# Mixture-of-experts block with a linear recurrence: routed weights of six groups split by two transfers and a negation

### What does this kernel compute?

```
xn  = layernorm(x)
h_t = lambda * h_(t-1) + B xn_t ;  lru = Re(C h) + D * xn
rw  = top 8 of 64 experts out of the best 4 of 8 groups, normalised, times 2.5
ffn = sum_e rw[t,e] * (silu(xn Wg_e) * (xn Wu_e)) Wd_e  +  shared expert
out = x + lru + ffn
```

### What does the change do?

Groups 4 to 9 (`SUMMED_GROUPS`) are no longer loaded raw by SP and split by ACT and POOL. For each of them POOL issues a transfer from HBM straight into w_hi, which rounds to reduced float32 (`high_part`); ACT then writes the negative of w_hi into w_lo, 128x1536 at once (`negate`); and POOL issues a second transfer from HBM that adds the same weights to w_lo (`low_part`), which leaves weight minus high part. `wait_block_lo` waits for that second transfer. Since no raw copy of these groups is left, their downs are all split: the groups 4, 6 and 8 change from full to split. `W_RING` goes from 4 to 5 groups; early_up has five places in place of six. SP loads groups 0 to 3 and 10 alone.

```diff
-    FULL_GROUPS = (0, 1, 4, 6, 8, GROUPS - 1)
-    W_RING = 4
+    FULL_GROUPS = (0, 1, GROUPS - 1)
+    SUMMED_GROUPS = range(4, GROUPS - 1)
+    W_RING = 5
...
-        early_up = sb("early_up", [P, RING, T])
+        early_up = sb("early_up", [P, EARLY, T])
...
+        def group_parts(i, h):
+            return w_parts[h][:, i % W_RING, :, :].rearrange("p k w -> p (k w)")
+
+        def group_source(i):
+            return routed[i].rearrange("p k c m -> p (k c m)")
...
-        SLOT_OF = {9: 7, 10: 8, 8: 9, 11: 10, 12: 12, 13: 13, 14: 15} | {
-            b: (b // KINDS - 1) * GU + b % KINDS + (b // KINDS == GROUPS - 2)
-            for b in range(5 * KINDS, BLOCKS) if b % KINDS < 2 or b // KINDS not in FULL_GROUPS}
+        SLOT_OF = {9: 7, 10: 8, 8: 9, 11: 10, BLOCKS - 3: U - 10, BLOCKS - 2: U - 9}
+        HIGH_SLOT = {5: 4, 9: 5} | {GU * i - 12: i for i in SUMMED_GROUPS[2:]}
+        NEGATE_SLOT = {11: 4} | {GU * i - 6: i for i in SUMMED_GROUPS[1:]}
+        LOW_SLOT = {10: 4} | {GU * i - 7: i for i in SUMMED_GROUPS[1:]}
...
         def wait_block_lo(eng, b):
-            eng.wait_ge(w_lo_ready, BLOCK_ORDER.index(b) + 1)
+            if b // KINDS in SUMMED_GROUPS:
+                eng.wait_ge(low_summed[b // KINDS], 16)
+            else:
+                eng.wait_ge(w_lo_ready, BLOCK_ORDER.index(b) + 1)
...
-            for i in range(2, GROUPS):
-                if i >= RAW_RING:
-
-                    for kind in range(2):
-                        wait_block_lo(sp, (i - RAW_RING) * KINDS + kind)
-                    if i - RAW_RING in FULL_GROUPS:
-                        sp.wait_ge(y_done, last_unit(i - RAW_RING) + 1)
-                    else:
-                        wait_block_lo(sp, (i - RAW_RING) * KINDS + 2)
-                sp.dma_start(raw_w[:, i % RAW_RING, :, :],
-                             routed[i].rearrange("p k c m -> p k (c m)")).then_inc(raw_loaded[i], 16)
-                if i == 3:
-                    sp.dma_start(x_res[:, :], x_feat).then_inc(res_loaded, 16)
+            for i in RAW_GROUPS[2:RAW_RING]:
+                sp.dma_start(raw_w[:, i, :, :].rearrange("p k w -> p (k w)"), group_source(i)).then_inc(raw_loaded[i], 16)
+            sp.dma_start(x_res[:, :], x_feat).then_inc(res_loaded, 16)
+
+
+            for kind in range(2):
+                wait_block_lo(sp, kind)
+            sp.wait_ge(y_done, last_unit(0) + 1)
+            sp.dma_start(raw_w[:, 0, :, :].rearrange("p k w -> p (k w)"), group_source(GROUPS - 1)).then_inc(
+                raw_loaded[GROUPS - 1], 16)
...
+            def high_part(i):
+
+                if i >= W_RING:
+                    pool.wait_ge(y_done, last_unit(i - W_RING) + 1)
+                pool.dma_start(group_parts(i, 0), group_source(i)).then_inc(high_loaded[i], 16)
+
+            def low_part(i):
+
+                pool.wait_ge(negated, i - SUMMED_GROUPS[0] + 1)
+                pool.dma_start(group_parts(i, 1), group_source(i), accum_op=ALU.add).then_inc(low_summed[i], 16)
...
             for u in range(EARLY, U - GU):
+                if u in LOW_SLOT:
+                    low_part(LOW_SLOT[u])
+                if u in HIGH_SLOT:
+                    high_part(HIGH_SLOT[u])
                 if u in POOL_LO:
                     lo(u)
...
+            def negate(i):
+
+                act.wait_ge(high_loaded[i], 16)
+                act.activation(group_parts(i, 1), group_parts(i, 0).bitcast(F32), ACT.Copy, scale=-1.0).then_inc(
+                    negated, 1)
...
                 for b in head.get(u, []) + slot_blocks(u):
                     block_hi(b)
+                if u in NEGATE_SLOT:
+                    negate(NEGATE_SLOT[u])
```

More of the change, by code:

```diff
@@ L195, in build @@
         first_loaded, first_down_loaded = sem("first_loaded"), sem("first_down_loaded")
-        raw_loaded = [sem(f"raw_loaded{i}") for i in range(GROUPS)]
+        raw_loaded, high_loaded, low_summed = (
+            [sem(f"{s}{i}") for i in range(GROUPS)] for s in ("raw_loaded", "high_loaded", "low_summed"))
+        negated = sem("negated")
         stored = sem("stored")
@@ L236, in rows @@
             return P if u >= SC else SH
+        RAW_GROUPS = [i for i in range(GROUPS) if i not in SUMMED_GROUPS]
         def block_part(b, h):
@@ L244, in raw_block @@
             i, kind = divmod(b, KINDS)
-            return raw_w[:, i % RAW_RING, kind, :]
+            return raw_w[:, RAW_GROUPS.index(i) % RAW_RING, kind, :]
+        def group_parts(i, h):
+            return w_parts[h][:, i % W_RING, :, :].rearrange("p k w -> p (k w)")
+        def group_source(i):
+            return routed[i].rearrange("p k c m -> p (k c m)")
         def unit_weights(u, kind):
@@ L258, in full_down @@
             i, c = divmod(u - SC, GU)
-            return raw_w[:, i % RAW_RING, 2, c * P:(c + 1) * P]
+            return raw_block(i * KINDS + 2)[:, c * P:(c + 1) * P]
         def last_unit(i):
```

### What does the profiler show before the change?

How to read it: one execution, slowest core, us unless ns; L and a number is a source line. 1 busy time by engine, 2 the same in 40 slices (tenths; PEclk the granted TensorE clock), 3 DMA queues, 4 the chain that set the end, 5 groups by cost and what they waited for, 6 DMA issues and landing times.

```text
span 118.1 us, 1499 instructions; the slowest of 8 cores (116.7 to 118.1 us)
## 1 busy us (share of the span) xinstructions
PE 112.4 (95%) x444; PEld 79.3 (67%) x444; DVE 86.9 (74%) x170; ACT 63.6 (54%) x120; POOL 81.3 (69%) x81
## 2 busy tenths in 40 slices
PE   6999999999999999599999999999999899999990
PEld 2357688566577678388777587876688575788770
DVE  0676994899624679665776899999899579898522
ACT  4038998474153989609837741726763613752100
POOL 4256999999700789997999879870849996553000
PEclk9999999999999999999999999999999999999999
DMA  2999980000250089700000019400034000000002
GB/s 86 124 311 287 330 308 4 0 0 6 29 237 0 0 283 233 289 0 6 0 0 0 0 31 329 176 0 0 6 96 171 0 0 0 0 0 0 0 0 89
DMA packets 2842, 10.12 MB, mean 86 GB/s; under 512 B 315, under 2 KB 1043, under 8 KB 2835
## 3 DMA queue, kind: packets, MB, share of 16 engines
q1 hardware_dynamic: 2835, 10.04, 27.5%
HBM read 9.78 MB, written 0.26 MB: 85 GB/s over the span
## 4 chain that ended last, share of the span: by engine, by line
PE 78%; POOL 11%; issue 4%; DMA 3%; DVE 1%; ACT 1%; SPq 0%; POOLq 0%; DVEq 0%
PE p_y L950 17%; PE p_u L914 8%; PE p_u L916 8%; PE p_u L915 7%; PE p_g L916 6%; PE p_g L915 6%; PE p_g L914 6%; POOL w_lo L446 5%; POOL hid_lo L479 4%; PE p_y L914 3%; PE p_y L916 3%; DMA x_in<-x_tok 3%; PE p_y L915 3%; PE p_s L914 2%; PE p_s L916 2%
## 5 line engine op out<-in xcount | busy, mean ns | idle before, releaser
L446 POOL TENSOR_TENSOR w_lo<-raw_w,w_hi 128x512 fp32r<-128x512 f32 x28 | 37.3, 1349 | 1.7 <-ACT w_hi L554 1.7
L720 DVE TENSOR_TENSOR up_w<-p_u,weight_T 128x512 f32<-128x512 f32 x41 | 28.0, 684 | 14.2 <-PE p_u L916 12.2
L577 ACT ACTIVATE p_g<-p_g 128x512 f32<-128x512 f32 x34 | 19.9, 585 | 22.6 <-PE p_g L916 22.6
L479 POOL TENSOR_TENSOR hid_lo<-hid,hid_hi 128x512 fp32r<-128x512 f32 x13 | 17.1, 1318 | 18.4 <-ACT hid_hi L588 18.4
L950 PE MATMUL p_y<-hid,raw_w 128*128 128x512 f32 x44 | 22.1, 592 | 0.0
L554 ACT CAST w_hi<-raw_w 128x512 fp32r<-128x512 f32 x28 | 17.4, 620 | 5.7 <-DMA raw_w<-routed 5.7
L914 PE MATMUL p_g<-x_hi,w_hi 128*128 128x512 f32 x37 | 20.3, 548 | 0.0
L914 PE MATMUL p_u<-x_hi,w_hi 128*128 128x512 f32 x44 | 17.9, 407 | 1.7 <-POOL w_lo L446 1.7
L735 DVE TENSOR_TENSOR hid<-p_g,up_w 128x512 f32<-128x512 f32 x26 | 17.9, 688 | 1.3 <-DVE up_w L720 0.5
L916 PE MATMUL p_u<-x_lo,w_hi 128*128 128x512 f32 x44 | 17.4, 396 | 0.0
L915 PE MATMUL p_u<-x_hi,w_lo 128*128 128x512 f32 x44 | 17.3, 394 | 0.0
(11 more groups left out here) (168 smaller groups left out, 178.6 us busy)
## 6 DMA issues: line engine op xcount, KB each, us to landing
raw_w<-routed SPq DMA_DIRECT2D x10, 768.0 KB, 8.1
raw_w<-routed SPq DMA_DIRECT2D x1, 512.0 KB, 7.1
x_in<-x_tok SPq DMA_DIRECT2D x2, 128.0 KB, 3.2
raw_w<-routed SPq DMA_DIRECT2D x1, 256.0 KB, 8.7
raw_lru<-lru_mats SPq DMA_DIRECT2D x1, 256.0 KB, 8.8
x_res<-x_feat SPq DMA_DIRECT2D x1, 256.0 KB, 12.9
y_feat<-early_up SPq DMA_DIRECT2D x2, 128.0 KB, 1.8
small_in<-small SPq DMA_DIRECT2D x1, 242.0 KB, 5.4
```

The costliest lines, as they stand in the source:

```text
L446: pool.tensor_tensor(block_part(b, 1), raw_block(b), block_part(b, 0).bitcast(F32), ALU.subtract).then_inc(w_lo_ready, 1)
L479: pool.tensor_tensor(hid_parts[1][:, u % RING, :], hid[:, u % RING, :], hid_parts[0][:, u % RING, :].bitcast(F32), ALU.subtract).then_inc( ...
L577: act.activation(early_silus[u][0:rows(u), :] if u < EARLY else gate, gate, ACT.Silu).then_inc(silu_ready, 1)
L720: dve.tensor_tensor(up_w[:, u % UP_RING, :], banks[UP_BANK[u]][:, :], weight_T[:, :], ALU.mult).then_inc(up_ready, 1)
```

### How long did it take before?

| | us |
|---|---|
| median of 3 runs | 119.87 (119.69 to 120.03) |
| profiled execution | 119.88 |
| its span on the slowest core (core 2) | 118.1 |
| spans of the eight cores | 116.7 to 118.1 |
| granted TensorE clock, mean of each core | 0.999 to 1.000 |
| DMA, HBM read per core | 9.78 MB |

### What happened to the run time?

Change in run time: -2.7%.

The changed kernel takes **117.45 us** (median; 116.52 to 119.15) against 119.85 before: ratio **0.973, 95% interval 0.970 to 0.975**. The forecast was 116.8, with a range of 115.7 to 120.6. The profiled execution took 116.52 us: a span of 114.6 and 1.9 around it; forecast was 116.8 for such an execution, so its sum is off by 0.3 us.

The account below looks back on a forecast made before the run. The prediction took PE to bound the kernel (busy 112.4 of 118.1 us), along with its waits for POOL. Its terms summed as 119.88 - 1.9 (a) - 2.0 (b) + 0.8 (f) = 116.8 us, range 115.7 to 120.6.

Parts of the forecast that it names:

- (a): PE's downs of groups 4, 6 and 8 become split: 12 units x 0.16 = 1.9 us less.
- (b): PE's stalls at the up passes of units 18 and 38, waiting for POOL's w_lo, go: 2.0 us, bounds 0 to 2.0.
- R4: Rival: another w_lo or hid_lo of POOL is late in units 10 to 18, 117.8 to 118.5; chance 0.20, shared with larger (f).
- (c): POOL loses 21.6 us of w_lo, gains 7.9 of hid_lo and 12 transfer issues at 1.0 us each: 80 us busy.
- R3: Rival: POOL's issues cost 2.5 to 3 us each, DVE's second rotation sum waits, (f) grows to 4: 120 us; chance 0.08.
- (d): ACT loses 9.9 us of casts, gains 7.1 of hid_hi and six negations of 1.5 us: about 70, no bound.
- (e): DMA: rounding plus adding transfer take 7.8 us a group, hidden with 2 us around each; excess over about 10.5 us costs.
- (f): DVE gains six hid_lo; those of units 26 and 28 hold PE's gates 30 and 32: 0.8 us lost, bounds 0 and 1.7.
- no correction is needed: Starting point of the sums: the profiled execution, 119.88 us, stands for the median of the runs shown, 119.87.

### Why the prediction held, point by point

- (a) 1.9 us for the downs: right. Periods went from 2.247 to 2.093 us (12 x 0.154 = 1.85), and undoing it alone cost 2.0.
- (b) 2.0 us of POOL waits: right for the two it named; 1.43 + 0.76 = 2.2 went. It overlooked the third, of 0.2 us at unit 22, which went too. No other wait for POOL took their place, the case that R4 kept open.
- (c) Issue cost 1.0 us, POOL 80: a size too large. Issues took 0.60 and 0.89 us (9 us in all, not 12), and POOL is busy 77.0. That alone excludes R3.
- (d) Negation 1.5 us and ACT 70: measured 1.49 and 69.8. ACT's wait for the rounding transfers is 0.8 us in all, far below the 4.5 that would reach PE.
- (e) 7.8 us a group for the pair, against a bound of 10.5: measured 7.0. Hidden, as taking the addition away showed. The windows held for PE, but landings were 4.6 to 10.6 us, and group 5 had 1.5 us left, less than "2 us around each transfer". The window from the rounding transfer to the negation, put at 8.2 us, was 6.1 for group 6 and 7.2 for group 7, whose transfers went out later than supposed; those are ACT's two waits of 0.4 us.
- (f) 0.8 us for DVE at gates 30 and 32: measured 0.76 in PE's gates. The place, the instruction and the reason (shorter scans) are as predicted; the share differs: gate 30 lost almost nothing, gate 32 nearly all. That the size agrees so well is partly luck: the scans got 0.85 us shorter (5.0 to 4.15), not the 1.5 that the 0.8 was worked out from.
- The sum: a span of 115 was predicted and 114.6 found. The three terms make 1.85 + 2.2 - 0.76 = 3.3 of the 3.5 us, and the wait at unit 22 the other 0.2.
- What failed is the step from the one profiled execution to the median: "no correction is needed" holds for the kernel before alone. The changed kernel's executions scatter from 116.4 to 119.4 us, by a late core and by time outside the span, so its median is 0.6 us over the forecast. In (f) I had priced DVE's instructions beside POOL by their usual duration, and no term of the sum had a core on which one of them stands for 3 us; whether that makes the late cores, and what makes the time outside the span, stays open.

### What carries over to other kernels?

Price such a change by PE's periods and by the waits it takes away, and then follow the engine that gets the moved work to the one instruction with the least slack; here that gave each of the three terms within 0.4 us. A transfer that takes 9 us to land is free while its window is longer, and costs more than its wait once it isn't, because the clock falls too. And count what POOL does beside DVE's instructions with two inputs in SBUF: a quieter stretch is a gain of its own, and an unbroken POOL run is a risk: it hit one to three of the eight cores here, and the slowest core sets the time.

### What did the runs show of the hardware that I had not expected?

A DVE sum of 0.68 us can stand 3.2, 3.9 or 8.4 us beside back-to-back POOL instructions, and it then ends 0.55 us after POOL's run, as if it had not begun before; on identical programs with nearly identical timing only some cores are hit. Adding makes a transfer of 768 KB cost 1.6 times its engine time, and its issue 0.89 us in place of 0.57. PE's long stalls cost more than their length: 24.3 us of waits made the span 34.3 us longer, as the granted clock fell to 0.50 behind them; behind the same wait of 1.8 us it fell on four cores and stayed full on four.
